# Attention kernel: the softmax divisors come out of the value matmuls 64-fold, their reciprocals out of ScalarE

### What does this kernel compute?

```python
h = _layernorm(x) * (1 + ca) + sa
k = jnp.einsum('ihd,bpd->biph', W_K, h)
q = jnp.einsum('ihd,bpd->biph', W_Q, h)
v = jnp.einsum('ihd,bpd->biph', W_V, h)
scores = jnp.einsum('biph,biqh->biqp', k, q)
attn = softmax(causal(scores) / sqrt(64), axis=-1)
z = jnp.einsum('biph,biqp->biqh', v, attn)
x = x + ga * jnp.einsum('df,bqf->bqd', W_O, z_flat)
h = _layernorm(x) * (1 + cb) + sb
x = x + gb * (shared_swiglu(h) + routed_swiglu(h))
```

### What was edited?

Beside each pair of V blocks stand 64 columns of ones (192 columns in place of 130). The first head's matmul takes its 64 columns of V and the ones, the second head's the ones and its 64 columns, so that each half of `z2` holds 64 rows of z and 64 equal rows of sums. VectorE copies the sums into `rec`, and ScalarE turns them over there as exp(-ln s). The transfers of sums and reciprocals are gone. The larger V takes 16 KB where x tiles and then four units of the shared weights lay: the x ring has 7 tiles in place of 8, elsewhere, and units 0 to 3 are loaded after the last value matmul in place of during attention. ScalarE writes V with one copy in place of two.

```diff
-VW = 130
+VW = 192
+NXT = 7
...
     R1 = R0 + 32 * KB
-    R2 = R1 + 33280
+    RX = R1 + 33280
+    R2 = RX + 16 * KB
...
-    xt = ([at(f"xt{i}", [128, D], F32, RX + 4 * KB * i) for i in range(4)]
-          + [at(f"xt{i + 4}", [128, D], F32, R5 + 4 * KB * i)
-             for i in range(4)])
+    xt = [at(f"xt{i}", [128, D], F32, o) for i, o in enumerate(
+        [R5 + 4 * KB * i for i in range(4)]
+        + [R2 + 8 * KB, R2 + 12 * KB, R3 + 26 * KB])]
...
                 for g in range(NG):
-                    send_sums(g)
...
-                    send_recips(g)
...
-                    e.matmul(z2[0:65, c:512], Vb[:, o:o + 65],
+                    e.matmul(z2[:, c:512], Vb[:, o:o + 128],
                              PT[i % 4][:, c:512], start=(pc == 0), stop=last,
                              skip_group_check=True)
                     if pc == 0 and g:
                         e.wait_ge(v_zb, g)
-                    e.matmul(z2[:, 512 + c:1024], Vb[:, o + 1:o + 129],
+                    e.matmul(z2[:, 512 + c:1024], Vb[:, o + 64:o + 192],
...
-                    e.copy(dst[:, :, 0:64], src[:, :, 0, :])
-                    e.copy(dst[:, :, 65:129], src[:, :, 1, :]
+                    e.copy(Vb[:].rearrange("p (f t h w) -> p f t h w", f=FC,
+                                           t=NB, h=3)[:, :, t, 0:3:2, :],
+                           S2[t % 2][:].rearrange("p (f h w) -> p f h w",
+                                                  f=FC, h=2)
                            ).then_inc(a_v, 1)
...
+                def turn_over(g):
+
+                    e.wait_ge(v_sum, 2 * g + 2)
+                    e.activation(rec[g % 2][:], rec[g % 2][:], AF.Ln
+                                 ).then_inc(a_lz, 1)
+                    e.wait_ge(a_lz, g + 1)
+                    e.activation(rec[g % 2][:], rec[g % 2][:], AF.Exp,
+                                 scale=-1.0).then_inc(a_rz, 1)
...
+                    if i % NPAIR == 6 and fc:
+                        turn_over(fc * NTC - 1)
+                    if i % NPAIR in (10, 20, 32):
+                        turn_over(fc * NTC + (10, 20, 32).index(i % NPAIR))
+                turn_over(NG - 1)
...
-                    e.tensor_copy(stA[g % 2][0:65, :], z2[0:65, 0:512]
+                    e.tensor_copy(stA[g % 2][:], z2[:, 0:512]
                                   ).then_inc(v_za, 1)
                     e.tensor_copy(stB[g % 2][:], z2[:, 512:1024]
                                   ).then_inc(v_zb, 1)
-                def recips(g):
-                    e.wait_ge(d_s2, 16 * (g + 1))
-                    e.reciprocal(rc[g % 2][:], sm[g % 2][:]
-                                 ).then_inc(v_rc, 1)
+                    e.wait_ge(v_za, g + 1)
+                    e.tensor_copy(rec[g % 2][0:64, :], stA[g % 2][64:128, :]
+                                  ).then_inc(v_sum, 1)
+                    e.wait_ge(v_zb, g + 1)
+                    e.tensor_copy(rec[g % 2][64:128, :], stB[g % 2][0:64, :]
+                                  ).then_inc(v_sum, 1)
...
                 def scale_z(g):
...
-                    e.wait_ge(d_r2, 32 * (g + 1))
-                    e.wait_ge(v_zb, g + 1)
+                    e.wait_ge(a_rz, g + 1)
...
-                    if fc:
-                        scale_z(g - 2)
                     keep_z(g)
                     if more:
                         keep_unit(u)
                     if fc:
-                        recips(g - 1)
+                        scale_z(g - 1)
                     side_work(g)
-                    recips(g)
                     if more:
                         keep_unit(u + 1)
-                    if fc:
-                        scale_z(g - 1)
+                    scale_z(g)
                     keep_z(g + 1)
...
-                        if fc == 1:
-                            e.wait_ge(a_nx, NB)
-                        if 1 <= fc <= 4:
-                            load_sh(e, fc - 1)
...
                 e.wait_ge(p_pv, NST)
+                for u in range(4):
+                    load_sh(e, u)
```

More of the change, by code:

```diff
@@ L111, in build_nc @@
     modrow_h = nc.dram_tensor("modrow", [6, D], F32, kind="Internal")
-    srow_h = nc.dram_tensor("srow", [NG, 2, 512], F32, kind="Internal")
-    rrow_h = nc.dram_tensor("rrow", [NG, 2, 512], F32, kind="Internal")
     xs_h = nc.dram_tensor("xs", [NSLOT, XW], BF16, kind="Internal")
@@ L128, in build_nc @@
     R8 = R7 + 12 * KB
-    RX = R8 + 12 * KB
-    R9 = RX + 16 * KB
+    R9 = R8 + 12 * KB
     RC = R9 + 16 * KB
@@ L219, in build_nc @@
     nm = put("nm", [128, 2 * NB], F32)
-    sm = [put(f"sm{i}", [128, 8], F32) for i in range(2)]
-    rc = [put(f"rc{i}", [128, 8], F32) for i in range(2)]
     mx = put("mx", [128, NB], F32)
@@ L246, in build_nc @@
         d_bc = [sem(f"d_bc{i}") for i in range(6)]
-        ld_x = [sem(f"ld_x{i}") for i in range(8)]
+        ld_x = [sem(f"ld_x{i}") for i in range(NXT)]
         ld_wv = sem("ld_wv")
@@ L270, in build_nc @@
             "p_s", "a_exp", "g_sel", "p_pv", "v_za", "v_zb"))
-        d_s1, d_s2, v_rc, d_r1, d_r2, v_zn, v_wo = (sem(n) for n in (
-            "d_s1", "d_s2", "v_rc", "d_r1", "d_r2", "v_zn", "v_wo"))
+        v_sum, a_lz, a_rz, v_zn, v_wo = (sem(n) for n in (
+            "v_sum", "a_lz", "a_rz", "v_zn", "v_wo"))
         p_wo, v_x2, p_lg, v_rt, p_rk, a_th, g_id, v_xs = (sem(n) for n in (
@@ L367, in _ @@
                 load_wm(17)
-                def send_sums(g):
-                    e.wait_ge(v_zb, g + 1)
[L371 to L394, removed]
                 for g in range(NG):
-                    send_sums(g)
                     for n in (18 + 2 * g, 19 + 2 * g):
@@ L806, in load_x @@
                 def load_x(t):
-                    e.dma_start(xt[t % 8][:],
+                    e.dma_start(xt[t % NXT][:],
                                 x_h.ap()[t * 128:(t + 1) * 128, :]
-                                ).then_inc(ld_x[t % 8], 16)
+                                ).then_inc(ld_x[t % NXT], 16)
                 e.wait_ge(d_c, 16)
@@ L818, in _ @@
                 e.copy(sa_bc[:], S2[0][:]).then_inc(a_bc, 1)
-                for t in range(4, 8):
+                for t in range(4, NXT):
                     load_x(t)
@@ L865, in _ @@
                     spread_of(t)
-                    normal(t, xt[t % 8][:])
-                    if t + 8 < NB:
+                    normal(t, xt[t % NXT][:])
+                    if t + NXT < NB:
                         e.wait_ge(a_nx, t + 1)
-                        load_x(t + 8)
+                        load_x(t + NXT)
                     if t >= 2:
@@ L1029, in _ @@
                     if t < NB:
-                        e.wait_ge(ld_x[t % 8], 16 * (t // 8 + 1))
-                        stats(t, xt[t % 8])
+                        e.wait_ge(ld_x[t % NXT], 16 * (t // NXT + 1))
+                        stats(t, xt[t % NXT])
                     if t == 1:
@@ L1108, in _ @@
                     side_work(g + 1)
-                    recips(g + 1)
-                    scale_z(g)
                     if more:
                         keep_unit(u + 3)
+                    scale_z(g + 1)
                     side_work(g + 2)
@@ L1116, in _ @@
                         keep_unit(u + 4)
-                    recips(g + 2)
-                    scale_z(g + 1)
-                    if more:
                         keep_unit(u + 5)
+                    scale_z(g + 2)
                     side_work(g + 3)
@@ L1126, in _ @@
                         keep_unit(u + 7)
-                scale_z(NG - 2)
-                recips(NG - 1)
+                scale_z(NG - 1)
                 def add_x(t):
@@ L1137, in _ @@
                 for t in range(NB + 1):
-                    if t == 9:
-                        scale_z(NG - 1)
                     if t < NB:
@@ L1273, in _ @@
                 e.memset(Vb[:].rearrange("p (b w) -> p b w", w=VW)
-                         [:, :, 64:65], 1.0).then_inc(g_one, 1)
+                         [:, :, 64:128], 1.0).then_inc(g_one, 1)
                 load_qk(1)
```

### What did one profiled run look like?

How to read it: one execution, slowest core, us unless ns; L and a number is a source line. 1 busy time by engine, 2 the same in 40 slices (tenths; PEclk the granted TensorE clock), 3 DMA queues, 4 the chain that set the end, 5 groups by cost and what they waited for, 6 DMA issues and landing times.

```text
span 1637.0 us, 23991 instructions; the slowest of 8 cores (1625.2 to 1637.0 us)
## 1 busy us (share of the span) xinstructions
PE 1407.0 (86%) x8080; PEld 723.4 (44%) x8080; DVE 554.5 (34%) x930; ACT 509.3 (31%) x775; POOL 349.9 (21%) x516
## 2 busy tenths in 40 slices
PE   3389979589799899689298999999999999999976
PEld 2244322123232234334164757647567576475442
DVE  4553534344433238712022223222132232321311
ACT  0355756456566655410011111111201111021010
POOL 1243222021121116720112112111121121211310
PEclk9999999789899999799599999999999999999997
DMA  9810344444422228699997987969969789689694
GB/s 273 218 40 1 124 130 117 136 130 123 130 73 61 45 67 266 164 188 103 204 146 137 190 161 157 171 141 193 175 136 190 146 173 177 133 189 176 125 179 120
DMA packets 81716, 237.55 MB, mean 145 GB/s; under 512 B 21632, under 2 KB 21632, under 8 KB 81216
## 3 DMA queue, kind: packets, MB, share of 16 engines
q0 software_dynamic: 41936, 146.87, 50.3%
q1 hardware_dynamic: 37360, 80.77, 15.4%
q10 hardware_dynamic: 2304, 8.39, 1.6%
HBM read 330.08 MB, written 40.14 MB: 226 GB/s over the span
## 4 chain that ended last, share of the span: by engine, by line
PE 64%; DMA 19%; DVE 5%; issue 4%; ACT 3%; SPq 2%; POOL 1%; another core or an unknown queue 1%; ACTq 0%; DVEq 0%; POOLq 0%
PE S L705 31%; PE ut L758 9%; PE z L758 6%; DMA ring<-wrt 5%; PE ut L516 4%; PE S L575 4%; PE z L597 4%; DMA srow<-stB 3%; DMA wf<-wmod 3%; PE z L602 3%; PE S L534 2%; DMA sm<-srow 2%; DMA rrow<-rc 2%; DMA y<-XR 2%; DMA xs<-xs 1%
## 5 line engine op out<-in xcount | busy, mean ns | idle before, releaser
L705 PE MATMUL S<-XgT,ring 128*128 128x384 bf16 x2048 | 339.7, 328 | 11.8 <-DMA ring<-wrt 10.4
L924 ACT ACTIVATE sil<-S 128x384 f32<-128x384 f32 (+2 forms) x240 | 109.0, 455 | 703.6 <-PE S L705 687.2
L1217 DVE TENSOR_TENSOR act<-sil,S 128x384 bf16<-128x384 f32 (+2 forms) x240 | 122.2, 509 | 454.3 <-PE S L705 429.4
L705 PEld LDWEIGHTS S<-XgT,ring 128*128 128x128 bf16 x2048 | 200.5, 98 | 149.4 <-issue 21.0
L886 ACT ACTIVATE PT<-S 128x1024 bf16<-128x1024 f32 x224 | 215.5, 1029 | 123.4 <-PE S L575 123.0
L705 PE MATMUL S<-Hb,shw 128*128 128x256 bf16 (+1 forms) x1792 | 229.5, 290 | 7.9 <-DVE act L1217 7.3
L301 POOL DMA_DIRECT2D ring<-wrt x192 | 102.5, 536 | 588.6 <-PE S L705 453.0
L705 PEld LDWEIGHTS S<-Hb,shw 128*128 128x128 bf16 x1792 | 175.4, 98 | 61.8 <-issue 16.3
L597 PE MATMUL z<-PT,Vb 128*65 128x512 bf16 (+1 forms) x320 | 124.9, 390 | 55.7 <-DVE stA L1048 52.0
L1326 POOL TENSOR_SCALAR_AFFINE_SELECT PT<-PT 128x256 bf16<-128x256 bf16 x128 | 60.7, 479 | 365.8 <-ACT PT L886 309.1
L575 PE MATMUL S<-Qb,Kb 64*128 64x512 bf16 (+3 forms) x640 | 119.8, 369 | 9.6 <-ACT PT L886 8.9
(11 more groups left out here) (107 smaller groups left out, 1214.2 us busy)
## 6 DMA issues: line engine op xcount, KB each, us to landing
ring<-wrt POOLq DMA_DIRECT2D x192, 512.0 KB, 12.8
wm<-wmod SPq DMA_DIRECT2D x32, 512.0 KB, 4.5
shw<-wsh POOLq DMA_DIRECT2D x24, 512.0 KB, 9.9
wf<-wmod SPq DMA_DIRECT2D x16, 512.0 KB, 13.0
xt<-x ACTq DMA_DIRECT2D x16, 512.0 KB, 6.8
rec<-rrow SPq DMA_DIRECT2D x64, 128.0 KB, 2.8
xw<-x SPq DMA_DIRECT2D x16, 512.0 KB, 5.7
y<-xw SPq DMA_DIRECT2D x16, 512.0 KB, 3.6
```

The costliest lines, as they stand in the source:

```text
L705: mm = e.matmul(out, w[:, m * 1024 + dc * 128: m * 1024 + (dc + 1) * 128], rhs, start=(dc == 0), stop=(dc == DC - 1), skip_group_check=True)
L924: e.activation(sil[q % 2][:, 0:n], S2[q % 2][:, 0:n], AF.Silu).then_inc(a_sl, 1)
L1217: e.tensor_mul(act[:, a0 + ic * n:a0 + (ic + 1) * n], sil[q % 2][:, 0:n], S2[q % 2][:, 512:512 + n]).then_inc(v_act, 1)
```

### How long did it take before?

| | before |
|---|---|
| median of 3 runs | 1640.54 us |
| profiled execution | 1638.55 us |
| its span on the slowest core | 1637.0 us |
| spans of the 8 cores | 1625.2 to 1637.0 us |
| mean granted TensorE clock by core | 0.948 to 0.954 |
| TensorE matmuls busy | 1407.0 us, 86% |
| VectorE busy | 554.5 us, 34% |
| ScalarE busy | 509.3 us, 31% |
| GpSimd busy | 349.9 us, 21% |
| value matmuls' wait for the copy of `z2` into `stA`, 165 to 604 us | 52.0 us in 11 waits |
| the same, 430 to 604 us | 8.9 us in 5 waits |
| ScalarE from 60 to 165 us: `Ln` and `Exp` in turn, 16 each | 1 table load, 1.28 us |

### What happened to the run time?

The edit saved 3.4% of the run time.

The kernel after takes 1585.12 us in the median of 4 runs, the kernel before 1640.22 us in the same sitting: a ratio of 0.966, with a 95% interval from 0.9641 to 0.9678. Runs in which one die has a lower clock stay in every median here and are left out of every ratio: of the kernel after it is one run at 1744.91 us (clock 0.83), beside three of 1582.73 to 1585.96 us. The profiled execution took 1584.27 us.

What follows compares the result with a forecast made beforehand. The prediction took TensorE in attention to be held up by the softmax divisors' transfers through DRAM. Its terms, -55 + 12 (ScalarE) + 3 (late shared units), summed to -40 us: 1600 us forecast, range 1587 to 1619 us.

Steps and rivals of the forecast that it cites:

- the term for ScalarE: Attention: two activations of 128x512 per group, 39 us in all, a third on the path, mostly last pair: 12 us added.
- The gain of 55 us: Attention: six of eight pairs, now some 57 us on average, fall to 48 us undisturbed: about 55 us gained.
- The 3 us for the late shared units: Just after attention: four late units of shared weights share the queues with the x loads, 3 us added.
- The mechanism: Attention: z2 copied out only when stA and stB are free, after four DRAM transfers; value matmuls wait 52.0 us.
- The other side: ScalarE's 39 us all on the path, VectorE's copies late, clock still low: about 1645 us; chance of slower 0.04.
- The clock: Attention: granted clock falls after long stalls, 0.87 from 290 to 360 us against 0.98 later; the lost clock is removed.

### Why was the prediction wrong?

The forecast was 1600 us, from 1587 to 1619; the kernel took 1585.12 us. Direction and stage were right, the gain of 40 us was too small: 55.1 us were measured.

**The main cause.** Attention got shorter by 56.3 us in the mean of the cores (432.8 to 376.5 us), because the transfers of sums and reciprocals through DRAM left SyncE's in-order queue and VectorE no longer waits for them. Put back as idle transfers that nobody reads, with ScalarE making the divisors and the matmuls 128 columns wide as in the kernel after, they made attention 37.7 us longer again: the modulation weights came late behind them (VectorE waited 46.1 us for them, against 7.8 us), and the copy of z out of PSUM stood behind VectorE. So wider matmuls and the new divisor did not bring that part. In the kernel before, the same queue showed at another place: VectorE stood 129.2 us at the reciprocal, until the sums had come back. The other 18.6 us are not taken apart: VectorE's dependence on the returned sums lies in them, and so do the loads of four units of shared weights, which the kernel before makes during attention.

**The step that failed: the term for ScalarE.** I counted a third of its new 39 us on the path, mostly in the last pair of heads: 12 us. ScalarE's new work measured 40.9 us, but with the two activations left out, attention was only 3.6 us shorter (376.5 to 372.9 us). The place was right and the size was not: the first seven pairs, with query and key blocks in between, took the work up whole (330.4 us with it, 331.0 without), and the last pair got 4.0 us shorter without it (46.0 to 42.0 us). By my own 0.6 us each, the eight activations of the last pair come to 5 us, so 12 us mostly there could not be. The slack of the other pairs is finite: with the activations twice, attention grew by 34.4 us.

**The gain of 55 us** was counted for the six middle pairs alone, at 48 us each. They came to 47.6 us each in the mean and gained 53.0 us together (338.3 to 285.3 us), a little less than forecast. The first and the last pair were put at nothing and gained too: with the turn-over left out, 2.2 us (47.5 to 45.3) and 5.0 us (47.0 to 42.0). In all the change without ScalarE's cost is worth 59.9 us in attention (432.8 to 372.9).

**The 3 us for the late shared units** did not show where I put them: from the projection to the first shared gate matmul it took 84.8 us in the mean, against 85.6 us before, and no wait of TensorE for those units' loads is seen. From there to the end it took 3.1 us more (952.6 against 949.5 us); whether the moved loads do that, no run shows. The sum by these sizes is -59.9 + 3.6 - 0.8 + 3.1 = -54.0 us, against 55.1 us between the medians.

**The mechanism was named wrongly in one point.** I wrote that z can be copied out only when its buffers are free. In the kernel before no copy waits for a buffer, and with four sets in place of two VectorE stood just as long at the reciprocal (129.8 us against 129.2) and the kernel took 1640.67 us. What held z were two engines that work in order, VectorE at the reciprocal and SyncE at each landing, and all that stood behind them. My second idea, that VectorE's place in line was all, fell as well: with four sets, the reciprocals taken a group later and all transfers kept, the kernel still took 1633.91 us, and VectorE waited 38.7 us for the broadcast reciprocals and 26.1 us for the weights. With the other loads moved to ScalarE's queue on top of that, the copy was hardly waited for (2.0 us in the mean) and the kernel took 1615.32 us.

**The other side**, 1645 us with ScalarE's work all on the path and the clock still low, was not near. The clock came back as forecast: 0.98 from 290 to 360 us, 0.87 before; what that alone is worth was not tried. Even with ScalarE's new work doubled the kernel took 1626.78 us.

### What carries over to other kernels?

When an engine waits for a transfer, look at what else stands in that transfer's queue: a queue that waits for a landing holds back unrelated loads, and those can end up on the path through another engine. Work added to an engine off the path is priced where the engine has no idle time, not by a share of its whole length: count how much of it falls there (here the last of eight pairs). One run that leaves it out and one that doubles it show where the slack ends. A wait named after the last buffer user may be an engine standing in line: check which instruction was ahead of it.

### What did the runs show of the hardware?

A small store lands late when large loads stand ahead of it in its queue. In the run with idle transfers, 160 to 430 us, SyncE issues the store of the reciprocals, and that of a modulation row, right behind two weight loads. Its issues by kind (count, KB each, median us from issue to landing):

```profile
wm<-wmod SPq DMA_DIRECT2D x30, 512.0 KB, 4.7
...
sm<-srow SPq DMA_DIRECT2D x19, 4.0 KB, 1.6
rrow<-sm SPq DMA_DIRECT2D x19, 4.0 KB, 3.9
modrow<-modc SPq DMA_DIRECT2D x3, 4.0 KB, 8.0
```

The same run from 430 to 570 us, where no weight loads are left:

```profile
sm<-srow SPq DMA_DIRECT2D x12, 4.0 KB, 1.8
rrow<-sm SPq DMA_DIRECT2D x12, 4.0 KB, 1.4
modrow<-modc SPq DMA_DIRECT2D x1, 4.0 KB, 1.4
```

And the run with the weight loads issued by ScalarE, 160 to 430 us:

```profile
rrow<-rc SPq DMA_DIRECT2D x18, 4.0 KB, 1.8
```

So a store of 4 KB took 3.9 or 8.0 us behind two loads of 512 KB, and 1.4 to 1.8 us without them: the waits for landings hold back the loads, and the loads hold back the landings. The Trainium skill, in "DMA: Bandwidth & Descriptors", section "Anatomy of one DMA — SWDGE (gpsimd) path", says of transfers issued by GpSimd that the fixed cost is mostly the receipt of the last write, which it calls "a surprisingly long delay especially when the write target is HBM". On SyncE's queue no such delay of stores shows: with nothing large ahead, the 4 KB store took 1.4 us and the 4 KB load 1.8 us.

Moving 38 loads and the four modulation rows from SyncE to ScalarE took 21.1 us off attention (414.2 to 393.1 us), though the same bytes moved. The Trainium skill, in "Trainium Kernel Development and Optimization", section "Key Constraints", says that issuing from several engines only saves the sequencer's issue time. Here more changed than that: the store of the reciprocals landed 1.8 us after its issue in place of 4.3 us (medians of 160 to 430 us), and SyncE's waits for landings no longer held back the weight loads. How the 21.1 us part between this and the issue time, no run shows.
